# A gated cross-attention block on one core: P turned by VectorE and two DMA passes in place of TensorE, with scores five slots ahead

## The edit

TensorE turns P no more. ScalarE now normalises (four activations with a scale for each head), VectorE transposes the 32x32 blocks of P, one DMA stores the result in a scratch tensor of device memory, and four DMAs fetch it back with the blocks in their places. ScalarE then takes the high part of the turned P from SBUF, and GpSimd subtracts for the low part. The columns of the turned P stand by quarters, and the copies of the weighed output put them back in order. Scores are made five slots ahead instead of three, and the rope projections and their weights two slots earlier; the ring of weight buffers has seven places instead of eight. In the last group, three small operations of the layer norm change places: GpSimd does two of them instead of VectorE.

```diff
-RING = 8
+RING = 7
+AHEAD = 5
+BLK = 32
+P_SLOTS = 4
...
+    def slot_of(n):
+        return (n // B, n % B) if n < UNITS else None
+    def units_in(u):
+        at = slot_of(u + AHEAD - 3)
+        return rope_units(*at) if at else []
+    def later_weights(u):
+        g, b = slot_of(u)
         return [("o", g, 2), ("o", g, 3)] if b == 0 and g >= 1 else []
 
-    def late_weights(g, b):
-
-        if b == 0 and g + 1 < G:
-            return [("q", g + 1, 3)]
-        if b in (3, 4) and g + 1 < G:
-            return [("o", g + 1, b - 3)]
+    def first_weights(u):
+        g, b = slot_of(u)
+        out = []
+        at = slot_of(u + AHEAD - 3)
+        if at:
+            gr, br = at
+            if br == 0 and gr + 1 < G:
+                out += [("q", gr + 1, 3)]
+            if br >= 5 and gr + 2 < G:
+                out += ([("k", gr + 2, 0)] if br == 5 else []) + [("q", gr + 2, br - 5)]
         if b in (1, 2) and g % 2 == 0 and g // 2 + 1 < PAIRS:
-            return [("v", g // 2 + 1, b - 1)]
-        if b >= 5 and g + 2 < G:
-            return ([("k", g + 2, 0)] if b == 5 else []) + [("q", g + 2, b - 5)]
+            out += [("v", g // 2 + 1, b - 1)]
+        if b in (5, 7) and g + 1 < G:
+            out += [("o", g + 1, (b - 5) // 2)]
         if 1 <= b <= 5 and g == G - 1:
-            return [[("gate", 0, 0), ("up", 0, 0), ("gate", 1, 0), ("up", 1, 0), ("down", 0, 0)][b - 1]]
-        return []
+            out += [[("gate", 0, 0), ("up", 0, 0), ("gate", 1, 0), ("up", 1, 0), ("down", 0, 0)][b - 1]]
+        return out
+    def slot_weights(u):
+        return first_weights(u) + later_weights(u)
...
-        prob = sb("prob", [P, 3, HPG, P])
+        prob = sb("prob", [P, 2, HPG, P])
+        turned = sb("turned", [P, HPG * P])
+        pt_raw = sb("pt_raw", [P, 2, HPG * P])
...
+        p_scratch = nc.dram_tensor("p_scratch", (P_SLOTS, P, HPG * P), F32, kind="Internal").ap()
...
-        ps_pt, ps_o, ps_wo = bank[4], bank[5], bank[6]
+        ps_o, ps_wo = bank[5], bank[6]
...
+        def by_quarter(ap):
+            return ap.rearrange("p (h i q) -> p i h q", h=HPG, q=BLK)
+        def quarters(ap):
+            return ap.rearrange("p (i h q) -> p i h q", h=HPG, q=BLK)
...
+            def put_probs(u):
+                n = u % P_SLOTS
+                sp.wait_ge(turned_ok, u + 1)
+                if u >= P_SLOTS:
+                    sp.wait_ge(p_in[n], 16 * 4 * (u // P_SLOTS))
+                sp.dma_start(p_scratch[n], turned[:, :]).then_inc(p_out[n], 16)
+            def fetch_probs(u):
+                n = u % P_SLOTS
+                sp.wait_ge(p_out[n], 16 * (u // P_SLOTS + 1))
+                if u >= 2:
+                    sp.wait_ge(pt_lo_ok, u - 1)
+                placed = p_scratch[n].rearrange("(i a) (k y) -> k a i y", a=BLK, k=4)
+                for k in range(4):
+                    to = pt_raw[k * BLK:(k + 1) * BLK, u % 2, :].rearrange("a (i y) -> a i y", i=4)
+                    sp.dma_start(to, placed[k]).then_inc(p_in[n], 16)
...
+            put_probs(0)
+            load_w(("q", 1, 3))
+            fetch_probs(0)
+            put_probs(1)
+            for blk in slot_weights(0):
+                load_w(blk)
+            fetch_probs(1)
+            put_probs(2)
+            for blk in slot_weights(1):
+                load_w(blk)
+            fetch_probs(2)
+            for u in range(UNITS):
+                if u + 3 < UNITS:
+                    put_probs(u + 3)
+                if u + 2 < UNITS:
+                    for blk in slot_weights(u + 2):
                         load_w(blk)
+                if u + 3 < UNITS:
+                    fetch_probs(u + 3)
...
-            def spread_probs(u):
-                pe.wait_ge(prob_ok, u + 1)
-                if u >= 1:
-                    pe.wait_ge(pt_lo_ok, u)
-                for h in range(HPG):
-                    mm = pe.transpose(ps_pt[:, h * P:(h + 1) * P], prob[:, u % 3, h, :], idn[:, :])
-                mm.then_inc(pt_done, 1)
...
-            spread_probs(0)
             scores(3)
-
-            for g in range(G):
-                for b in range(B):
-                    u = g * B + b
-                    units = rope_units(g, b)
-                    if u == 0:
-                        project_rope(units[0])
-                        weigh_values(0)
-                        spread_probs(1)
-                        project_rope(units[1])
-                        continue
-                    weigh_values(u)
-                    if u + 1 < UNITS:
-                        spread_probs(u + 1)
+            project_rope((1, 0, 0))
+            project_rope((1, 0, 1))
+            project_rope((1, 0, 2))
+            scores(4)
+
+            for u in range(UNITS):
+                g, b = slot_of(u)
+                weigh_values(u)
+                if u >= 1:
                     project_out(u - 1)
-                    if u + 3 < UNITS:
-                        scores(u + 3)
-                    if g % 2 == 1 and g // 2 + 1 < PAIRS:
-                        project_v(g // 2 + 1, b)
-                    for unit in units:
-                        project_rope(unit)
-                    if g == G - 1 and 2 <= b <= 5:
-                        last_transpose_x(b - 2)
-                    if g == G - 1 and b == 6:
-                        gate(0)
-                    if g == G - 1 and b == 7:
-                        up(0)
+                if u + AHEAD < UNITS:
+                    scores(u + AHEAD)
+                if g % 2 == 1 and g // 2 + 1 < PAIRS:
+                    project_v(g // 2 + 1, b)
+                for unit in units_in(u):
+                    project_rope(unit)
+                if g == G - 1 and 3 <= b <= 6:
+                    last_transpose_x(b - 3)
+                if g == G - 1 and b == 7:
+                    gate(0)
             project_out(UNITS - 1)
+            up(0)
...
+                if u >= 2:
+                    act.wait_ge(turned_ok, u - 1)
                 for h in range(HPG):
-                    e = act.activation(prob[:, u % 3, h, :], ps_s[u % 2][:, h * P:(h + 1) * P], ACT.Exp,
+                    e = act.activation(prob[:, u % 2, h, :], ps_s[u % 2][:, h * P:(h + 1) * P], ACT.Exp,
                                        bias=nmax[:, u % 4, h:h + 1], scale=-1.0, accum_out=rsum[:, u % 4, h:h + 1])
                 e.then_inc(exp_ok, 1)
 
+            def normalise(u):
+                act.wait_ge(rinv_ok, u + 1)
+                for h in range(HPG):
+                    p1 = prob[:, u % 2, h, :]
+                    e = act.activation(p1, p1, ACT.Copy, scale=rinv[:, u % 4, h:h + 1])
+                e.then_inc(prob_ok, 1)
+
             def take_probs(u):
-                act.wait_ge(pt_done, u + 1)
-                act.activation(pt_hi[:, :], ps_pt[:, :], ACT.Copy).then_inc(pt_hi_ok, 1)
+                act.wait_ge(p_in[u % P_SLOTS], 16 * 4 * (u // P_SLOTS + 1))
+                if u >= 1:
+                    act.wait_ge(o_done, u)
+                act.activation(pt_hi[:, :], pt_raw[:, u % 2, :], ACT.Copy).then_inc(pt_hi_ok, 1)
 
             def take_outputs(u):
                 act.wait_ge(o_done, u + 1)
-                act.activation(ot_hi[:, u % 2, :], ps_o[:, :], ACT.Copy).then_inc(ot_hi_ok, 1)
+                act.activation(by_quarter(ot_hi[:, u % 2, :]), quarters(ps_o[:, :]), ACT.Copy).then_inc(ot_hi_ok, 1)
...
+                take_outputs(u)
+                if u + 1 < UNITS:
+                    take_probs(u + 1)
+                for blk in first_weights(u):
+                    split_w(blk)
+                if u + AHEAD - 1 < UNITS:
+                    exponentials(u + AHEAD - 1)
+                for blk in later_weights(u):
+                    split_w(blk)
+                if u + AHEAD - 1 < UNITS:
+                    normalise(u + AHEAD - 1)
+                if g % 2 == 1 and g // 2 + 1 < PAIRS:
+                    take_v(g // 2 + 1, b)
+                if g == G - 1 and 2 <= b <= 5:
+                    last_row(b - 2)
+                for unit in units_in(u):
+                    swap_halves(unit)
+                if g == G - 1 and 3 <= b <= 6:
+                    last_xn(b - 3)
...
-            def split_probs(u):
-                dve.wait_ge(pt_hi_ok, u + 1)
-                sub(pt_lo[:, :], ps_pt[:, :], pt_hi[:, :]).then_inc(pt_lo_ok, 1)
+            def turn_probs(u):
+                dve.wait_ge(prob_ok, u + 1)
+                if u >= 1:
+                    dve.wait_ge(p_out[(u - 1) % P_SLOTS], 16 * ((u - 1) // P_SLOTS + 1))
+                dve.transpose(turned[:, :].rearrange("p (k h q) -> p h k q", h=HPG, q=BLK),
+                              prob[:, u % 2, :, :].rearrange("p h (k q) -> p h k q", q=BLK)).then_inc(turned_ok, 1)
 
             def split_outputs(u):
                 dve.wait_ge(ot_hi_ok, u + 1)
-                sub(ot_lo[:, u % 2, :], ps_o[:, :], ot_hi[:, u % 2, :]).then_inc(ot_lo_ok, 1)
```

(234 more changed lines are left out.)

## The program it belongs to

```python
x = x + tanh(g_xattn[0]) * xattn(layernorm(x), ctx, ctx, mask, wq, wk, wv, wo)
x = x + tanh(g_ffn[0]) * ffn(layernorm(x), W_gate, W_up, W_down)
# xattn: 32 query heads on 8 key/value heads, head size 128, rope on q and k
scores = einsum('bhgqd,bhkd->bhgqk', qg, k) / sqrt(128)
w = softmax(where(mask, scores, -1e9), axis=-1)
out = einsum('bhgqk,bhkd->bhgqd', w, v)      # then out @ wo
# ffn: (silu(x @ W_gate.T) * (x @ W_up.T)) @ W_down.T, width 1376
```

## Where the time went without the edit

| what | value |
|---|---|
| time, median of 3 runs | 775.63 us (775.3 to 777.83) |
| time of the profiled execution | 776.5 us |
| span of the profiled execution | 774.7 us |
| PE busy | 764.3 us (99%) |
| DVE busy | 411.9 us (53%) |
| ACT busy | 399.0 us (52%) |
| POOL busy | 369.9 us (48%) |
| DMA queue q1 | 45.43 MB, 19.0% |

### One profiled run, no edit

The page is one execution under the profiler, slowest core; times in us unless marked ns, Lnnn a source line. Parts: engine busy times, 40 slices in busy tenths (PEclk is TensorE's granted clock), DMA queues, the critical chain, the costliest instruction groups (busy, mean ns, idle before and its releaser), DMA issues.

```text
span 774.7 us, 11017 instructions
## 1 busy us (share of the span) xinstructions
PE 764.3 (99%) x3944; PEld 647.4 (84%) x3944; DVE 411.9 (53%) x707; ACT 399.0 (52%) x1066; POOL 369.9 (48%) x313
## 2 busy tenths in 40 slices
PE   7999999999999999999999999999999999999998
PEld 7878888888888888888888888888888888888886
DVE  5677655555555564565664555665795322232223
ACT  5786465445645554555555455654683433233241
POOL 3657545334544553455465244543453545445451
PEclk9999999999999999999999999999999999999999
DMA  8421111001210110011011011100110333343311
GB/s 317 148 69 55 42 41 45 25 14 41 55 41 28 47 50 3 26 46 64 28 53 55 2 28 42 55 1 28 28 55 14 113 92 94 108 138 96 108 28 54
DMA packets 25492, 46.12 MB, mean 60 GB/s; under 512 B 2912, under 2 KB 3552, under 8 KB 25440
## 3 DMA queue, kind: packets, MB, share of 16 engines
q1 hardware_dynamic: 25440, 45.43, 19.0%
HBM read 43.32 MB, written 2.10 MB: 59 GB/s over the span
## 4 chain that ended last, share of the span: by engine, by line
PE 93%; ACT 3%; DVE 2%; DMA 1%; issue 1%; POOL 0%; SPq 0%; ACTq 0%
PE bank L320 27%; PE bank L322 27%; PE bank L321 27%; PE bank L397 7%; PE bank L406 3%; ACT prob L588 1%; DMA raw<-in_wv 1%; DVE stats L767 1%; PE bank L339 0%; POOL rstd L975 0%; DVE acc L955 0%; DVE xn_lo L751 0%; ACT xn_hi L582 0%; ACT swap L610 0%; ACT swap L611 0%
## 5 line engine op out<-in xcount | busy, mean ns | idle before, releaser
L988 POOL TENSOR_TENSOR q_rot<-rope_c,rope_s 128x512 f32<-128x512 f32 x64 | 83.3, 1302 | 167.6 <-DVE rope_s L803 167.6
L961 POOL TENSOR_TENSOR c_lo<-raw,c_hi 128x512 fp32r<-128x512 f32 x66 | 92.4, 1424 | 78.4 <-ACT c_hi L578 78.4
L610 ACT ACTIVATE swap<-bank 64x512 f32<-64x512 f32 x80 | 47.7, 597 | 145.7 <-PE bank L322 145.5
L798 DVE TENSOR_TENSOR rope_c<-bank,tables 128x512 f32<-128x512 f32 x80 | 55.1, 688 | 101.1 <-ACT swap L611 101.1
L993 POOL TENSOR_TENSOR prob<-prob,rinv 128x512 f32<-128x512 f32 x64 | 67.5, 1055 | 80.3 <-DVE rinv L826 80.1
L320 PE MATMUL bank<-wo_hi,ot_hi 128*128 128x512 f32 x256 | 105.7, 413 | 0.0
L320 PE MATMUL bank<-xn_hi,wq_hi 128*128 128x512 f32 x256 | 102.6, 401 | 1.5 <-DVE rope_c L798 1.2
L322 PE MATMUL bank<-wo_hi,ot_lo 128*128 128x512 f32 x256 | 100.5, 392 | 0.0
L321 PE MATMUL bank<-xn_lo,wq_hi 128*128 128x512 f32 x256 | 100.0, 391 | 0.0
L321 PE MATMUL bank<-wo_lo,ot_hi 128*128 128x512 f32 x256 | 99.9, 390 | 0.0
L322 PE MATMUL bank<-xn_hi,wq_lo 128*128 128x512 f32 x256 | 99.8, 390 | 0.0
(11 more groups left out here) (90 smaller groups left out, 1717.6 us busy)
## 6 DMA issues: line engine op xcount, KB each, us to landing
raw<-in_w_ffn SPq DMA_DIRECT2D x66, 256.0 KB, 2.6
raw<-in_wq SPq DMA_DIRECT2D x32, 256.0 KB, 2.7
raw<-in_wo SPq DMA_DIRECT2D x32, 256.0 KB, 2.6
q_rot<-in_ctx_t SPq DMA_DIRECT2D x8, 256.0 KB, 5.6
raw<-in_wv SPq DMA_DIRECT2D x8, 256.0 KB, 2.7
raw<-in_wk SPq DMA_DIRECT2D x8, 256.0 KB, 2.8
acc<-in_x SPq DMA_DIRECT2D x8, 256.0 KB, 6.7
out<-acc SPq DMA_DIRECT2D x8, 256.0 KB, 2.1
```

The costliest lines, as they stand in the source:

```text
L610: act.activation(swap[0:P // 2, n % 2, :], ps[P // 2:P, :], ACT.Copy)
L798: dve.tensor_tensor(heads(rope_c[:, n % 2, :]), heads(ps_rope[n % 2][:, :]), over_heads(cos_k if unit[2] == 0 else cos_q), ALU.mult).then_ ...
L961: return pool.tensor_tensor(out_lo, whole, f32(hi), ALU.subtract)
L988: pool.tensor_tensor(rotated(unit), rope_c[:, n % 2, :], rope_s[:, n % 2, :], ALU.add).then_inc(rot_ok, 1)
```

## A guess before measuring

TensorE, busy in 99% of the span, was taken to bound the kernel. 775.6 us, less 27 for the turns, plus 4 of friction, gave 752 us, 8 times in 10 between 745 and 768.

## On the chip

Run time went down by 2.9%.

The changed kernel takes 753.64 us (median of 4 runs, 752.22 to 754.96) against 775.46 us for the kernel before, measured beside it: a ratio of 0.9711, 95% interval 0.9697 to 0.9726, so about 22 us less. The profiled execution took 754.96 us, with a span of 753.2 us.

What follows compares the result with a forecast made beforehand.

Steps and rivals of the forecast that it cites:

- The first term: In the 64 attention slots, the four turns of P cost about 0.43 us each; 27 us leave TensorE.
- The forecast's cross-check: In the chain that ended last, the turns' line L406 is 3% of the span, about 23 us.
- The second term: Friction in the last ten slots, without rope work, and in the longer prologue: 4 us charged for both.
- That the added work fits: From 130 to 500 us VectorE, ScalarE and GpSimd, busy 58%, 54% and 47%, have room; scalings at most 1.5 us a slot.
- The strongest way to the other side: P's two passes land late, ScalarE holds up what follows, 0.6 us lost a slot: about 787 us; slower given 0.10.

## Afterwards

### Why the prediction came true, and which of its terms were off

**What the gain is.** The forecast was 752 us, from 27 us that leave the engine that bounds the kernel and 4 us of friction; 753.64 us were measured against 775.46. The main cause is the time of the four turns on TensorE. With nothing but four turns of a constant put back in each slot of the changed kernel, it took 779.83 us, 26.2 us more. These turns wait for no data, so neither the wait for the normalisation nor the new order of work is the source. The kernel before with its turns left out took 749.53 us, 26.3 us less than 775.86: about the same price in the old order, although VectorE's subtraction took longer in that run (a median of 1.45 us instead of 0.68).

**The first term, 64 slots at 0.43 us, was off twice, and that the errors cancelled was luck.** The price of a slot was read from one gap, from the weighing's last matmul to the second one of the output projection. By the distance from slot to slot it is 0.48 us, over 40 long slots: 0.36 us from the start of the turns to the next matmul, 0.08 us more in the step after that (0.31 us for 0.23), and about 0.04 us because the other steps of the output projection run at 0.231 us behind the turns and at 0.227 without them. The forecast's cross-check, the 3% or about 23 us that the chain puts on the turns' line, holds the first of these three alone: 64 x 0.36 us is 23 us. On the other side, not all 64 slots are bound by TensorE. From the 56th weighing to the 64th the changed kernel takes 36.26 us and the one with the turns put back 37.39: 1.1 us for 8 slots instead of 3.8. In the traces the 52 slots from the 3rd to the 54th hold 25.1 us of the difference between these two runs, whose spans differ by 25.4.

**The second term, 4 us of friction, had the right size and only part of its place.** The changed kernel with the turns put back was 4.0 us slower than the kernel before. The forecast put this on the last slots, with a look at VectorE, and on the prologue. In the traces of these two runs TensorE's idle time differs by 2.5 us up to the third weighing, and by 0.4 us from the 55th to the 64th: the prologue has most of it. In the changed kernel itself, which has no turns to fill the short slots, it is 3.1 and 2.6 us more than in the kernel before. With ScalarE's normalisation cut to a stub the kernel took 750.79 us, with the first weighing 3.1 us earlier. That ties much of the prologue's loss to this work, by its load on ScalarE (98% busy from 60 to 70 us) or by the longer way from scores to P. What holds the short slots isn't settled: from 535 to 560 us of the changed kernel ScalarE is busy 90% of the time and VectorE 78%. Moving P's subtraction from GpSimd back to VectorE left the time the same (753.12 us), although it took 2.1 us from the wait that the profile put first; VectorE needed a median of 1.45 us for it, and GpSimd 1.29. TensorE's clock has a part in it, too: in the changed kernel's profile eight matmul steps in the prologue took 0.42 instead of 0.23 us at a granted clock of 0.54 to 0.61, some 1.6 us. Three of this kernel's four runs have a mean granted clock of 0.997 and took 753.43 to 754.96 us; the one at 1.000 took 752.22.

**That the added work fits was right.** In the long slots, from 130 to 500 us, TensorE is busy without a break with ScalarE at 71% and VectorE at 60%. The four scalings take 1.28 us a slot on ScalarE, the block transpose 0.70 us on VectorE, and the subtraction 1.29 us on GpSimd.

**The strongest way to the other side, that P lands late, did not happen.** Each transfer of the store and the fetch lands 2.0 us (median) after its issue. ScalarE reads P between 6.0 and 17.7 us after VectorE has turned it, and none of ScalarE's waits in the trace is for the fetch. With both passes left out, so that P is only half turned, the kernel took 754.91 us, no less than with them. That the scores, moved two slots ahead, make this room is argued: no run keeps the trip with the scores at three slots. The 787 us that the forecast gave for this case goes with 0.6 us lost in a slot in all; 0.6 us on top of the turns' price, as it says, would be about 814 us. The Trainium skill, "DMA: Bandwidth & Descriptors", section "Rules for kernel authors", says to issue a DMA early and wait on its semaphore late so that the fixed setup cost overlaps. This pair of runs agrees: 753.64 us with the two passes in each slot, 754.91 without.

**The longer way was the cheaper one.** The Trainium skill, "VectorE: DVE Perf Modes", section "Rules for kernel authors", sends a 128x128 transpose to TensorE where a PSUM destination will do. Here the measurement decides otherwise: the four turns on TensorE are the shorter route, and yet the way by VectorE (0.70 us a slot) and two DMA passes won 22 us, as the engine of the direct route was the one that bounds the slots.

### What to carry to other kernels

Where one engine is busy in all of a stage, price a piece of its work by the distance from slot to slot and not by its own instructions: here 0.48 us against 0.36. A detour of many times that length, through other engines and device memory, cost nothing in the long slots here, with the data made 6 us or more before it is read; what it cost came at the ends, mostly in a longer prologue. Count only the slots that the relieved engine bounds: the eight short ones gave 1.1 us instead of 3.8. A wait names the engine that came last, and moving that engine's work need not shorten anything: look first at what the work costs on the other engine.

### What the hardware showed that was not expected

The matmuls behind four float32 turns run a little slower for the rest of the output projection, 0.231 us a step against 0.227, although the granted clock is 1.00 in both. VectorE's subtraction of 128x512 took 0.68 us in every slot with P in PSUM (0.675 to 0.684). With P in SBUF it took a median of 1.45 us, both in the kernel before with its turns left out and in the changed kernel with this subtraction back on VectorE; in both, the ones that ran with GpSimd idle (five in all) took 0.68 us. And the lower clock came and went. After the wait of 1.84 us at 76 us the clock granted in the changed kernel's profile fell to about 0.6 of full speed until 80 us:

```profile
76.00:78.00 2.00, 1.91 (x5) 1.59 (x6) 1.46 (x3) 1.73 (x7) 0.03 (x1) 0.61 0.51 181
78.00:80.00 2.00, 2.00 (x6) 1.54 (x6) 0.97 (x2) 1.96 (x4) 0.00 (x0) 0.54 0.44 149
```

Near 0.5 of full speed is the lower level, 1.2 of 2.4 GHz; eight matmul steps of 0.42 instead of 0.23 us cost some 1.6 us there (76.42 to 79.81 us). In the run without the DMA trip the longest wait of this kind was 1.8 us too, and the clock stayed at 1.00 there; it had fallen once from 10 to 20 us instead, to a mean of 0.84, which the changed kernel's profile doesn't show. With P's subtraction back on VectorE the wait was 1.88 us, and the clock stayed at 1.00 behind it. So a wait of the same length brings such a fall in one execution and none in another, and a time built on one trace can be off by that much.
